# A four-layer float32 block on one core: GpSimd clears the value buffer first, and the orders of all engines and the PSUM banks are laid out anew

## What was changed

GpSimd runs `SET.1` (clear `V0`, then write its column of ones) ahead of `SET.2` and `SET.0`. Nothing else of the code differs, but all five order tables and the banks are new; no step is added, dropped or moved to another engine. The load of coefficients and masks, `LL`, now stands ahead of `LC.1.7` and `LW.wv1.0` comes just before it; `WC` keeps its place after `Q1.8`. The stretches of the tables that the text below speaks of (cut from the whole):

```diff
 POOL (GpSimd), opening
-SET.2 SET.0 SET.1 LNs.0.0 LNs.0.1 L.wkv.1 L.wq0.0 L.wq0.2 L.wq0.3 KM.0 LNs.0.3 CL.0.3 LNs.0.2 KM.1 LNs.0.4 LNs.0.5
+SET.1 SET.2 SET.0 LNs.0.0 LNs.0.1 L.wkv.1 L.wq0.0 L.wq0.2 L.wq0.3 KM.0 LNs.0.3 LNs.0.2 CL.0.3 L.wo.1 KM.1 LNs.0.4
 ACT (ScalarE), opening
-SET.8 LNn.0.0 W.wkv.0 XT.0.0 W.wkv.1 XT.0.1 W.wq0.0 W.wq0.1 W.wq0.2 V0.1 V0.0 W.wq0.3 K0.0 CT.0.2 Q0.0.0 CT.0.3
+SET.8 LNn.0.0 W.wkv.0 W.wkv.1 XT.0.1 XT.0.0 W.wq0.0 W.wq0.1 V0.0 V0.1 W.wq0.2 K0.0 W.wq0.3 CT.0.2 Q0.0.0 Q0.0.1
 PE (TensorE; step:bank), opening
-XT.0.0:3 XT.0.1:0 V0.1:2 V0.0:7 Q0.0.0:3 K0.0:7 Q0.0.1:4 MX.0.1:0
+XT.0.1:1 XT.0.0:0 V0.0:3 V0.1:6 K0.0:7 Q0.0.0:3 Q0.0.1:1 MX.0.1:2
 PE, around the second LoRA product
-XT.1.2:2 ST.7.0:4 XT.1.3:1 ZB.6:7 PV.7.1:3 PV.7.0:4 XT.2.0:3 LT.1:2 WO.6:5 ZT.7:4 K1.0:0 ZB.7:6
+ST.7.0:2 XT.1.2:1 ZT.6:4 XT.1.3:6 PV.7.1:7 PV.7.0:0 XT.2.0:4 ZB.6:2 K1.1:3 LT.1:0 XT.2.1:6 WO.6:5 ZT.7:7 K1.0:1
 POOL, ahead of it
-CL.1.0 KM.6 KM.7 L.w0.1 LNs.1.0 LNs.1.3 LNs.1.2 LNs.2.0 L.wk1.0 L.wk1.2 L.wk1.1 LNs.1.4 SET.5 CL.1.1 LNs.2.1
+CL.1.1 LNs.1.2 KM.7 L.wk1.0 LNs.1.3 SET.4 L.wk1.1 CL.1.0 LNs.2.0 LNs.2.1 SET.5 LNs.1.5 LNs.1.4 L.wk1.2 L.wq1.1
 SP (the DMA queue), around the load of coefficients and masks
-LW.wv1.2 LC.1.4 LC.1.5 QX.7 QX.6 LC.1.6 LC.1.7 LW.wv1.3 LL QX.9 QX.8 QX.11 QX.10 LW.dft.1
+LC.1.4 QX.4 LC.1.5 QX.5 QX.7 LW.wv1.0 LC.1.6 QX.6 LL QX.9 QX.8 LW.dft.1 LC.1.7 QX.11 QX.10 LW.dft.2
```

More of the change, by code:

```diff
@@ L41 @@
 SP_TEXT = """
[L42 to L50, removed]
+LX.0 LX.1 LC.0.0 LW.wkv.0 LI LW.wkv.1 LC.0.1 LW.wq0.0 LW.wq0.1 LW.wq0.2 LW.wq0.3 LX.2 LC.0.2 LX.3 LX.4 LC.0.3 LX.5
@@ new lines @@
+LW.wo.3 LW.wo.1 LC.0.5 LX.6 LS LX.7 LO KL.0 LC.0.4 QL.0 DM.0 QL.1 KL.1 LW.wo.0 LW.w0.3 LW.wo.2 DM.1 OW.0.1 ZR.0
+OW.0.0 QL.2 OR.0 DM.2 LW.w0.0 OW.1.1 OW.1.0 ZR.1 LC.0.6 LC.0.7 OR.1 LW.lb.0 QL.3 DM.3 OW.2.1 LW.w0.2 ZR.2 OW.2.0
+LW.la.0 QL.4 OR.2 KL.2 LC.1.1 OW.3.0 ZR.3 OW.3.1 DM.4 OR.3 LW.w0.1 KL.3 LW.wk1.3 QL.5 DM.5 QL.6 LW.wk1.2 LC.1.0
+OW.4.0 ZR.4 OW.4.1 LW.wk1.0 LW.wk1.1 OR.4 DM.6 ZR.5 OW.5.1 OW.5.0 OR.5 QL.7 DM.7 OW.6.0 OW.6.1 ZR.6 OR.6 OW.7.0
+OW.7.1 ZR.7 LC.1.2 OR.7 LC.1.3 LW.wq1.0 LW.wq1.1 LW.wq1.2 LE LW.wq1.3 QX.1 LW.wv1.1 LW.wv1.2 QX.0 LW.wv1.3 QX.2 QX.3
@@ L51 @@
+LC.1.4 QX.4 LC.1.5 QX.5 QX.7 LW.wv1.0 LC.1.6 QX.6 LL QX.9 QX.8 LW.dft.1 LC.1.7 QX.11 QX.10 LW.dft.2 LW.dft.0
+LW.dft.3 QX.13 QX.12 LW.wbase.3 LC.2.4 QX.14 LW.wbase.0 QX.15 LW.wbase.2 LC.2.5 LC.2.2 LW.wbase.1 LB LC.2.3 LC.2.0
+LC.2.1 OUT.7 OUT.6 OUT.4 OUT.5 OUT.2 OUT.3 OUT.0 OH.1.1 OH.1.0
 """
 PE_TEXT = """
-XT.0.0:3 XT.0.1:0 V0.1:2 V0.0:7 Q0.0.0:3 K0.0:7 Q0.0.1:4 MX.0.1:0 MX.0.0:2 V0.2:6 XT.0.3:7 MX.0.2:0 MX.0.3:4 V0.3:6
-XT.0.2:1 MX.1.1:2 MT.0:4 K0.1:0 MX.1.3:6 MX.1.2:4 Q0.1.0:1 Q0.1.1:2 ST.0.1:6 ST.0.0:0 MX.2.1:4 XT.0.5:3 ST.0.2:6
@@ L56 @@
[L56 to L70, removed]
@@ L71 @@
-V1.3:0 PV1.7:2 PV1.6:1 OX1.7:0 V1.0:3 OX1.6:2 PV1.4:0 PV1.5:1 V1.1:2 XT.3.6:1 OX1.5:3 OX1.4:0 PV1.3:2 PV1.2:3
-OX1.3:2 F1.6:0 XT.3.7:3 OX1.2:2 PV1.0:1 PV1.1:0 XT.3.4:1 F1.7:3 OX1.0:0 XT.3.5:1 XT.3.2:2 OX1.1:3 F1.4:0 F1.5:1
-XT.3.3:0 F1.2:2 XT.3.0:0 F1.3:3 XT.3.1:2 F1.0:1 FH.1.1:0 FH.1.0:2
+XT.0.1:1 XT.0.0:0 V0.0:3 V0.1:6 K0.0:7 Q0.0.0:3 Q0.0.1:1 MX.0.1:2 MX.0.0:4 V0.2:6 MX.0.2:0 MX.0.3:2 XT.0.3:7 V0.3:4
+XT.0.2:1 K0.1:0 MT.0:3 MX.1.2:4 MX.1.3:6 MX.1.1:2 Q0.1.0:1 Q0.1.1:2 ST.0.1:6 MX.1.0:4 ST.0.0:0 XT.0.4:3 ST.0.3:6
@@ new lines @@
+MX.2.1:4 ST.0.2:0 PV.0.0:2 XT.0.5:7 MT.1:6 PV.0.1:0 MX.2.3:4 MX.2.0:2 MX.2.2:6 Q0.2.0:0 ST.1.1:4 ST.1.2:6 ST.1.3:2
+Q0.2.1:1 MT.2:2 ZT.0:0 ST.1.0:6 MX.3.1:4 MX.3.2:2 PV.1.1:0 PV.1.0:7 ZB.0:4 V0.5:0 ST.2.3:6 MX.3.3:2 ST.2.1:4 V0.4:1
+ZT.1:0 XT.0.6:7 MX.3.0:2 ST.2.2:4 ST.2.0:0 WO.0:6 MT.3:2 K0.2:7 ZB.1:0 XT.0.7:2 PV.2.1:1 PV.2.0:3 MX.4.0:0 ST.3.1:6
+ST.3.0:4 WO.1:3 ST.3.2:4 ST.3.3:0 MX.4.2:6 ZT.2:2 V0.6:3 MX.5.2:6 MX.4.3:4 MX.4.1:0 PV.3.0:2 PV.3.1:3 V0.7:7
+MX.5.1:1 ZB.2:3 K0.3:0 MT.4:5 Q0.3.1:7 ZT.3:3 XT.1.1:6 MX.5.3:4 MX.5.0:0 WO.2:2 ST.4.3:6 MX.6.2:4 ZB.3:1 MT.5:0
@@ new lines @@
+Q0.3.0:3 ST.4.2:4 ST.4.1:0 ST.4.0:6 WO.3:2 XT.1.0:6 PV.4.0:3 MX.6.3:4 ST.5.0:0 MX.6.0:6 PV.4.1:2 ST.5.2:0 ST.5.3:4
+MX.6.1:2 LT.0:7 MX.7.1:0 ST.5.1:2 PV.5.1:5 ZT.4:4 MT.6:6 PV.5.0:0 MX.7.2:6 MX.7.0:2 MX.7.3:4 F0.0:1 ZT.5:6 ZB.4:7
+ST.6.0:2 ST.6.2:4 MT.7:6 F0.1:0 ST.6.1:6 ST.6.3:2 ZB.5:1 WO.4:5 PV.6.0:4 PV.6.1:6 ST.7.3:2 ST.7.1:4 ST.7.2:0 WO.5:7
+ST.7.0:2 XT.1.2:1 ZT.6:4 XT.1.3:6 PV.7.1:7 PV.7.0:0 XT.2.0:4 ZB.6:2 K1.1:3 LT.1:0 XT.2.1:6 WO.6:5 ZT.7:7 K1.0:1
+ZB.7:3 XT.1.5:5 F0.3:2 WO.7:6 XT.1.4:5 F0.2:7 Q1.1:2 Q1.0:7 LT.2:5 K1.3:3 Q1.3:1 F0.5:4 Q1.2:7 XT.2.2:2 S1.0:0
@@ new lines @@
+S1.1:4 XT.2.3:7 F0.4:2 SM.0:0 K1.2:6 Q1.4:3 XT.1.7:7 XT.1.6:6 SM.1:0 S1.2:2 S1.3:0 Q1.5:7 K1.4:4 Q1.7:7 SM.2:0
+LT.3:5 SM.3:0 K1.5:2 K1.7:3 K1.6:1 S1.5:4 S1.4:6 Q1.6:2 XT.2.5:3 F0.7:1 XT.2.4:0 SM.5:0 F0.6:2 SM.4:0 Q1.9:3 S1.6:0
+S1.7:4 Q1.8:2 SM.6:0 K1.9:6 SM.7:0 K1.8:0 Q1.10:3 Q1.11:2 XT.2.6:1 XT.2.7:0 S1.8:6 S1.9:4 K1.10:2 SM.8:0 K1.11:1
+Q1.13:7 SM.9:0 Q1.12:3 S1.11:0 S1.10:4 Q1.15:6 K1.12:7 SM.11:0 SM.10:0 K1.13:3 Q1.14:2 WM:1 S1.12:4 S1.13:2 K1.14:6
+K1.15:7 SM.12:0 V1.6:1 WE.0:4 SM.13:0 S1.14:5 S1.15:0 WE.3:2 SM.14:0 WE.1:7 SM.15:0 V1.7:4 WE.2:2 V1.4:0 V1.5:1
@@ L74 @@
+V1.2:3 V1.3:0 PV1.6:3 PV1.7:2 OX1.6:3 V1.0:0 PV1.4:1 PV1.5:2 OX1.4:1 OX1.7:3 V1.1:0 OX1.5:3 XT.3.6:1 PV1.3:0 PV1.2:3
+OX1.3:0 F1.6:2 OX1.2:1 XT.3.7:3 PV1.0:0 PV1.1:1 XT.3.4:2 F1.7:3 OX1.1:0 OX1.0:1 XT.3.5:2 XT.3.2:3 F1.4:0 F1.5:2
+XT.3.3:0 F1.2:1 XT.3.0:2 F1.3:0 XT.3.1:3 F1.0:1 FH.1.1:3 FH.1.0:0
 """
 ACT_TEXT = """
-SET.8 LNn.0.0 W.wkv.0 XT.0.0 W.wkv.1 XT.0.1 W.wq0.0 W.wq0.1 W.wq0.2 V0.1 V0.0 W.wq0.3 K0.0 CT.0.2 Q0.0.0 CT.0.3
-Q0.0.1 LNn.0.3 V0.2 XT.0.3 LNn.0.2 V0.3 XT.0.2 MT.0 W.wo.3 K0.1 CT.0.4 LNn.0.4 Q0.1.0 Q0.1.1 ST.0.1 ST.0.0 ST.0.2
@@ L79 @@
[L79 to L88, removed]
@@ L89 @@
-SM.11 SM.10 Q1.14 K1.13 WM Q1.15 K1.15 FM.2 SM.12 K1.14 CT.2.4 SM.13 SM.14 SM.15 FM.3 W.wbase.2 CT.2.5 CT.2.2 EC
-CT.2.3 W.wbase.3 FP.3 W.wbase.1 V1.5 V1.4 CT.2.0 W.wbase.0 V1.3 V1.2 PV1.7 FP.1 PV1.6 CT.2.1 V1.0 PV1.5 FP.0 LNn.3.6
-PV1.4 V1.1 XT.3.6 PV1.3 PV1.2 LNn.3.7 LNn.3.4 XT.3.7 PV1.0 XT.3.4 PV1.1 XT.3.5 LNn.3.3 XT.3.2 XT.3.3 XT.3.0 XT.3.1
+SET.8 LNn.0.0 W.wkv.0 W.wkv.1 XT.0.1 XT.0.0 W.wq0.0 W.wq0.1 V0.0 V0.1 W.wq0.2 K0.0 W.wq0.3 CT.0.2 Q0.0.0 Q0.0.1
+CT.0.3 LNn.0.3 W.wo.1 LNn.0.2 XT.0.3 V0.2 V0.3 XT.0.2 MT.0 W.wo.3 CT.0.4 K0.1 Q0.1.0 LNn.0.4 CT.0.5 Q0.1.1 ST.0.1
@@ new lines @@
+ST.0.0 ST.0.3 ST.0.2 XT.0.4 XT.0.5 PV.0.0 MT.1 PV.0.1 W.wo.0 W.wo.2 Q0.2.0 ST.1.1 ST.1.2 ST.1.3 W.w0.3 MT.2 ST.1.0
+ZE.0 PV.1.1 PV.1.0 Q0.2.1 OX.0 V0.5 ST.2.3 ST.2.1 V0.4 XT.0.6 ST.2.2 CT.0.7 ZE.1 ST.2.0 MT.3 K0.2 XT.0.7 OX.1 PV.2.1
+PV.2.0 CT.0.6 ST.3.1 ST.3.0 ST.3.2 ST.3.3 W.lb.0 W.la.0 V0.6 PV.3.1 PV.3.0 ZE.2 V0.7 K0.3 MT.4 W.w0.0 OX.2 Q0.3.1
+W.w0.2 XT.1.1 ZE.3 ST.4.3 W.w0.1 OX.3 MT.5 Q0.3.0 ST.4.2 ST.4.1 ST.4.0 CT.1.1 XT.1.0 PV.4.0 ST.5.0 PV.4.1 ST.5.2
+ST.5.3 LT.0 ST.5.1 MT.6 PV.5.1 PV.5.0 ZE.4 OX.4 ST.6.2 ST.6.0 MT.7 ZE.5 W.wk1.0 W.wk1.1 ST.6.1 W.wk1.2 ST.6.3
@@ new lines @@
+LNn.1.3 OX.5 PV.6.0 PV.6.1 CT.1.0 ST.7.2 ST.7.3 ST.7.1 C0 ST.7.0 W.wk1.3 XT.1.2 XT.1.3 ZE.6 PV.7.0 PV.7.1 OX.6
+LNn.1.5 LT.1 K1.1 LNn.1.4 XT.2.1 ZE.7 K1.0 XT.2.0 OX.7 XT.1.5 BV W.wq1.0 W.wq1.1 XT.1.4 Q1.1 W.wq1.3 LT.2 Q1.0 Q1.3
+W.wq1.2 LNn.2.3 Q1.2 XT.2.2 K1.3 XT.2.3 LNn.1.6 SM.0 K1.2 Q1.4 CT.1.2 XT.1.7 CT.1.3 SM.1 Q1.5 XT.1.6 SM.2 K1.4 LT.3
+SM.3 K1.5 Q1.7 FM.0 K1.7 CT.1.5 K1.6 Q1.6 CT.1.4 XT.2.5 SM.5 XT.2.4 W.wv1.2 Q1.9 SM.4 Q1.8 W.wv1.0 SM.6 K1.9 LNn.2.6
+K1.8 W.wv1.1 Q1.11 SM.7 XT.2.7 Q1.10 XT.2.6 W.wv1.3 SM.8 CT.1.7 K1.10 K1.11 Q1.13 SM.9 CT.1.6 Q1.12 FM.1 SM.11 K1.12
@@ L92 @@
+SM.10 K1.13 Q1.15 Q1.14 WM FM.2 K1.14 K1.15 SM.12 CT.2.4 SM.13 SM.14 SM.15 CT.2.5 W.wbase.1 FM.3 EC CT.2.2 W.wbase.3
+W.wbase.2 W.wbase.0 V1.4 CT.2.3 FP.3 CT.2.0 FP.1 V1.5 V1.2 CT.2.1 PV1.6 V1.3 PV1.7 PV1.4 V1.0 PV1.5 FP.0 LNn.3.6
+V1.1 XT.3.6 PV1.3 PV1.2 LNn.3.7 XT.3.7 LNn.3.4 XT.3.4 PV1.0 PV1.1 XT.3.5 XT.3.2 LNn.3.3 XT.3.3 XT.3.0 XT.3.1
 """
 DVE_TEXT = """
-SET.6 LNs.0.0 LNs.0.1 LNn.0.1 XT.0.0 C0 XT.0.1 L.wkv.0 L.wq0.1 LNs.0.4 LNs.0.2 K0.0 LNs.0.3 Q0.0.0 CL.0.2 MX.0.1
-Q0.0.1 MX.0.0 MX.0.2 MX.0.3 XT.0.3 XT.0.2 LNs.0.5 K0.1 MX.1.1 LNn.0.5 MX.1.2 MX.1.3 Q0.1.0 CL.0.4 MX.2.1 Q0.1.1
@@ L97 @@
[L97 to L111, removed]
+SET.6 LNs.0.0 LNs.0.1 LNn.0.1 L.wkv.0 XT.0.1 XT.0.0 L.wq0.1 K0.0 C0 LNs.0.2 LNs.0.3 Q0.0.0 LNs.0.4 CL.0.2 MX.0.1
@@ new lines @@
+Q0.0.1 MX.0.0 MX.0.2 MX.0.3 XT.0.3 XT.0.2 MX.1.3 MX.1.1 L.wo.3 K0.1 LNs.0.5 Q0.1.0 MX.1.2 CL.0.5 MX.1.0 Q0.1.1
+LNn.0.5 MX.2.1 XT.0.4 XT.0.5 MX.2.3 MX.2.0 MX.2.2 Q0.2.0 CL.0.4 LNs.0.6 ZT.0 LNs.0.7 MX.3.1 LNn.0.6 MX.3.2 ZB.0
+Q0.2.1 OX.0 MX.3.3 ZT.1 MX.3.0 LNn.0.7 XT.0.6 L.w0.3 WO.0 K0.2 ZB.1 XT.0.7 OX.1 C1 MX.4.0 LNs.1.0 WO.1 MX.4.2 SET.3
+ZT.2 MX.5.2 MX.4.3 MX.4.1 LNs.1.1 MX.5.1 L.la.0 LNn.1.1 ZB.2 K0.3 OX.2 Q0.3.1 ZT.3 MX.5.3 XT.1.1 MX.5.0 L.lb.0
+MX.6.2 WO.2 ZB.3 OX.3 LNn.1.0 Q0.3.0 LNs.1.2 WO.3 XT.1.0 MX.6.3 MX.6.0 MX.6.1 MX.7.1 LT.0 ZT.4 MX.7.2 MX.7.0 LNs.1.3
@@ new lines @@
+MX.7.3 ZT.5 ZB.4 OX.4 F0.0 LNs.2.0 F0.1 LNn.1.2 ZB.5 LNs.2.1 WO.4 OX.5 LNs.1.4 WO.5 LNs.1.5 LNn.2.1 ZT.6 LNn.2.0
```

(9 more changed lines are left out.)

12 lines of the change are left out of this document (6 added, 6 removed).

## What the kernel has to compute

```python
x = x + L0_attention(layernorm(x), ctx, ctx, Wq, Wk, Wv, Wo)     # 32 query heads, 8 key/value heads
x = x + L0_ffn(layernorm(x), weight, bias, lora_A, lora_B, starts)   # linear + LoRA per sample
x = x + L1_attention(layernorm(x), ctx, ctx, Wq, Wk, Wv, ...)    # 16 heads; softmax over axis 0 (batch x heads)
x = x + L1_ffn(layernorm(x), W_base, b_base, enc, coefs, masks)  # linear + real Fourier transform
# x: 8 x 128 x 512 float32
```

## The kernel as it stood

| quantity | value |
|---|---|
| time, median of 3 | 300.64 us (300.59 to 301.2) |
| profiled execution: its own time / its span | 303.18 us / 301.4 us |
| TensorE busy with matmuls | 287.6 us (95%) |
| VectorE / ScalarE / GpSimd busy | 231.9 / 165.9 / 150.4 us |
| mean granted TensorE clock | 0.994 |
| mean DMA rate | 131 GB/s |

### One profiled run, no edit

The page is one execution under the profiler, slowest core; times in us unless marked ns, Lnnn a source line. Parts: engine busy times, 40 slices in busy tenths (PEclk is TensorE's granted clock), DMA queues, the critical chain, the costliest instruction groups (busy, mean ns, idle before and its releaser), DMA issues.

```text
span 301.4 us, 6276 instructions
## 1 busy us (share of the span) xinstructions
PE 287.6 (95%) x2136; PEld 226.1 (75%) x2136; DVE 231.9 (77%) x358; ACT 165.9 (55%) x284; POOL 150.4 (50%) x194
## 2 busy tenths in 40 slices
...
GB/s 240 292 159 125 291 206 215 216 212 204 104 240 139 192 150 110 173 104 167 0 104 77 31 50 162 77 159 55 156 125 92 194 65 72 2 0 2 88 89 104
DMA packets 35784, 39.52 MB, mean 131 GB/s; under 512 B 3928, under 2 KB 21848, under 8 KB 35754
## 3 DMA queue, kind: packets, MB, share of 16 engines
...
...
## 4 chain that ended last, share of the span: by engine, by line
PE 72%; issue 10%; POOL 6%; DVE 5%; DMA 3%; ACT 3%; SPq 0%; ACTq 0%; POOLq 0%; DVEq 0%
PE ps L494 15%; PE ps L496 14%; PE ps L495 14%; PE ps L859 4%; PE ps L693 3%; PE ps L783 3%; PE ps L750 3%; PE ps L898 3%; PE ps L871 2%; POOL slot_l L1464 2%; PE ps L683 2%; PE ps L772 2%; DMA O<-o_dram 2%; DMA QS<-negmax 2%; DVE OT_l L1236 2%
## 5 line engine op out<-in xcount | busy, mean ns | idle before, releaser
L1260 DVE TENSOR_REDUCE mx<-ps 128x8 f32<-128x1024 f32 x32 | 38.1, 1218 | 3.0 <-PE ps L750 2.8
L1464 POOL TENSOR_TENSOR slot_l<-stg,slot_h 128x512 fp32r<-128x512 f32 x19 | 25.9, 1374 | 23.7 <-ACT slot_h L967 23.7
L494 PE MATMUL ps<-xT_h,slot_h 128*128 128x256 f32 x128 | 37.0, 289 | 0.6 <-POOL slot_l L1464 0.6
L496 PE MATMUL ps<-xT_h,slot_l 128*128 128x256 f32 x128 | 35.9, 281 | 0.0
L495 PE MATMUL ps<-xT_l,slot_h 128*128 128x256 f32 x128 | 35.9, 281 | 0.0
L1476 POOL TENSOR_SCALAR var_eps<-moments 128x1 f32<-128x1 f32 x32 | 8.7, 271 | 53.4 <-DVE moments L1221 52.6
L1046 ACT ACTIVATE PT<-ps 128x1024 f32<-128x1024 f32 x32 | 31.3, 1027 | 5.4 <-PE ps L772 5.3
L1506 POOL TENSOR_TENSOR zpart<-P 128x512 f32<-128x512 f32 x16 | 21.3, 1332 | 24.7 <-ACT P L1123 23.7
L494 PEld LDWEIGHTS ps<-xT_h,slot_h 128*128 128x128 f32 x128 | 24.2, 189 | 2.6 <-issue 1.4
L495 PEld LDWEIGHTS ps<-xT_l,slot_h 128*128 128x128 f32 x128 | 24.2, 189 | 0.2
L992 ACT ACTIVATE xT_h<-ps 128x512 fp32r<-128x512 f32 x24 | 14.0, 601 | 18.6 <-PE ps L693 18.4
...
## 6 DMA issues: line engine op xcount, KB each, us to landing
...
```

Of the source, the lines that this page charges most:

```text
L494: eng.matmul(dst, left[0], right[0], start=start, stop=False)
L496: return eng.matmul(dst, left[1], right[0], start=False, stop=stop)
L1260: dve.tensor_reduce(mx[:, b % 2, :].rearrange("p (x r) -> p r x", r=REP)[:, r, :], wide(step).rearrange("p k (g t) -> p (k g) t", g=4), AX ...
L1464: pool.tensor_tensor(lo, src, hi.bitcast(F32), ALU.subtract).then_inc(w_lo_pool, 1)
```

## Forecast, written ahead of the run

The prediction took TensorE to bound the kernel, 287.6 of 301.4 us busy. It summed 300.64 - 1.7 (start) - 0.3 (LoRA product LT.1, net) = 298.6 us, range 296.2 to 300.9.

## On the chip

The kernel now needs 2.5% less time.

| | before | after |
|---|---|---|
| time, median | 300.92 us (300.59 to 302.69, 4 runs) | 294.0 us (293.01 to 294.25, 4 runs) |
| ratio, 95% interval | | 0.975 (0.971 to 0.980) |
| profiled execution: time / span | in the table of before | 294.25 / 292.5 us |
| TensorE busy | in the table of before | 284.9 us (97%) |

What follows compares the result with a forecast made beforehand.

Steps and rivals of the forecast that it cites:

- What bounds the kernel: Whole kernel: TensorE bounds it, 287.6 of 301.4 us busy; only removing its idle or slow-clock time pays.
- The opening: Kernel start: clearing the value buffer first starts TensorE's work about 1.9 us earlier; 1.5 to 1.9 us gained, say 1.7.
- The second LoRA product: At LT.1: TensorE's 1.96 us wait for VectorE and about 1.4 us of slow clock; up to 3.4 us could go.
- I take half of it less 1.4 us for new small waits, so 0.3 us net: Half of LT.1's up to 3.4 us, less 1.4 us for new small waits elsewhere from the new tables: 0.3 us net.
- The load of coefficients and masks: The moved load of coefficients and masks: it released nobody late, so nothing was counted for it.

## Review

### Why the prediction was wrong

**What bounds the kernel.** The forecast said that TensorE does, and that only its idle or slow-clock time can be won. Right: with the change TensorE is busy 97% of the span, and its waits add up to 4.4 us.

**The opening, 1.7 us.** Clearing the value buffer first was to move the start by 1.9 us, of which 1.5 to 1.9 would be kept. Right in mechanism and size: in the old order that edit alone moved TensorE's first matmul from 3.91 to 1.93 us and the first Q product from 14.71 to 12.72, and took the kernel from 300.43 to 298.78 us, 1.65 us (the interval allows 0.15 to 2.5). In the new order, with the value buffer put back to third, the kernel took 295.53 us, 1.5 us more than the whole change.

**The second LoRA product.** The forecast priced TensorE's wait (1.96 us) and the slow clock behind it (1.4 us) at up to 3.4 us, from one trace. That execution took 303.18 us, among the longest of its kernel: in 28 of 38 others the mean clock was 0.999 or more, and their median was 300.24 us, against 302.90 for the ten with a clock of 0.994. The wait hangs on the attention output's way through HBM, which varies. With the value buffer first and the order otherwise old, the wait was 0.54 us and the clock stayed at 1.00. Taking the wait away alone, by letting VectorE do the transpose's rest first, gave 300.39 against 300.57 us, as 1.60 us came up one product later. The 3.4 us was not there to be won in most executions. The forecast also named `ZB.6` as work that the new order puts ahead of this product; the old order has it ahead of it too, and only `K1.1` is new there.

**The step that failed: "I take half of it less 1.4 us for new small waits, so 0.3 us net".** The forecast counted two places of waiting, and set down everything else that the new tables do as a loss of 1.4 us. It was a gain, and the largest one. The main cause of the 6.9 us is the first attention, between 57 and 96 us: in the old order TensorE there waits six times, 0.33 to 0.51 us a time, for PSUM banks and operands that VectorE, ScalarE or a transfer has yet to hand over, and in the new one not once. It is so in four traces of kernels with the old order in this stretch (2.35 to 3.13 us of such waits in each) and in four with the new one (none of 0.15 us or more). From its first Q product to its first LoRA product TensorE idles 2.97 us in the old order with the value buffer first and 0.40 us after the change; the first LoRA product then starts at 96.17 us and at 92.42 us, 3.75 us apart. So 2.57 us of that lead are idle time taken away; most of the rest is shorter busy time in the same stretch (some 0.8 us in the two score products), whose reason is not shown. The two kernels' profiled executions differ by 298.10 - 294.25 = 3.85 us, so that lead is the whole rest of the gain in them. The size of what was there to be won could have been read from the trace of before: eight waits with their releasers between 60 and 120 us, 0.18 to 1.09 us each and 3.73 us together. That the new tables would win it could not.

**Behind it, nothing net.** From the start of the last matmul of the second product of the first linear layer (`F0.1`, L831) to the start of the kernel's last matmul the old order needs 293.34 - 109.10 = 184.24 us and the new one 289.49 - 105.44 = 184.05 us:

```profile
109.10 0.40 PE L831 MATMUL ps<-lb_l,lora_t 128*128 128x512 f32 x1
...
218.89 1.51 PE L935 MATMUL ps<-stg,cs 128*64 128x512 f32 x6
...
293.34 0.28 PE L496 MATMUL ps<-slot_h,xT_l 128*128 128x256 f32 x1
```

These are the old order's rows (value buffer first), and here are after's:

```profile
105.44 0.40 PE L831 MATMUL ps<-lb_l,lora_t 128*128 128x512 f32 x1
...
213.53 1.94 PE L935 MATMUL ps<-stg,cs 128*64 128x512 f32 x8
...
289.49 0.28 PE L496 MATMUL ps<-slot_h,xT_l 128*128 128x256 f32 x1
```

The lead grows from 3.7 to 5.4 us by the product of the masked coefficients (L935) and is back at 3.9 by the end, with after's waits of 0.41, 0.17, 0.80 and 0.31 us on the way. A run says the same: with the new order up to about 130 us and the old one behind, the kernel took 294.54 us, the whole change 294.0. Whatever the new order wins behind 109 us, it gives back. The load of coefficients and masks, for which the forecast counted nothing, lies in that second part.

**The terms together.** By medians, 1.65 us for the opening and 298.78 - 294.0 = 4.8 us for the rest; the traces explain 3.85 of the 4.8, and the remaining 0.9 is the distance between a median and a profiled execution of a kernel that spread from 297.54 to 301.76 us.

**What stays open.** Which of order and banks took the small waits away. The old order with the value buffer first and banks picked by a simple rule for 32 fills took 303.93 us, 5.1 us more than without them. One wait of 2.35 us in its trace comes from a moved bank, and the clock is 0.51 for 3 us behind it; another of 1.20 us stands ahead of the first changed fill. So banks can cost microseconds, but that layout is not the new one.
